# Second attention: exponentials and the expert rows' copy ahead of the keys' spread in ScalarE's order

## What was changed

In ScalarE's order of the second attention the four exponentials now follow the copy of the maxima, the expert rows' copy follows them, and then come the two spreads, keys and queries, of the next iteration. In the kernel before the order was maxima, keys' spread, expert rows' copy, exponentials, queries' spread.

```diff
                         if on(0):
                             maxima_copied(i)
+                            for r in range(UNITS):
+                                exps(i, r)
+                        if on(-3):
+                            rows_copied(old)
                         if on(1):
                             spread(nx, Kbd, Kt, "kbd")
-                        if on(-3):
-                            rows_copied(old)
-                        if on(0):
-                            for r in range(UNITS):
-                                exps(i, r)
-                        if on(1):
                             spread(nx, Qbd, Qt, "qbd")
```

## The computation

```python
Q = (query @ Wq + bq).reshape(B, T, H, hd).transpose(0, 2, 1, 3)
K = (key @ Wk + bk).reshape(B, -1, H, hd).transpose(0, 2, 1, 3)
V = (value @ Wv + bv).reshape(B, -1, H, hd).transpose(0, 2, 1, 3)
Q = Q * cos + _rotate_half(Q) * sin
K = K * cos + _rotate_half(K) * sin
scores = jnp.einsum('bhtd,bhsd->bhts', Q, K) / jnp.sqrt(jnp.asarray(hd, Q.dtype))
attn = jax.nn.softmax(scores, axis=-1)
context = jnp.einsum('bhts,bhsd->bhtd', attn, V)
...
x = x + _L1_xattn_ref(_layernorm(x, axis=-1), ctx_1024, ctx_1024, ...)
x = x + _L1_ffn_ref(_layernorm(x, axis=-1), ...)   # router: softmax(xf @ gate_w.T), top 2 of 8
```

## Baseline

| what | before |
|---|---|
| median of 3 runs | 1711.58 us |
| the profiled execution, its time | 1712.07 us |
| the profiled execution, its span | 1710.3 us |
| mean granted TensorE clock | 0.922 |
| PE busy | 1356.0 us (79%) |
| VectorE (DVE) busy | 1167.0 us (68%) |
| GpSimd (POOL) busy | 1091.2 us (64%) |
| ScalarE (ACT) busy | 960.5 us (56%) |
| reduction of the scores (L611) in the second attention, first and last start | 870.3 and 1239.3 us |

### Its profile

How to read it: one execution, slowest core, us unless ns; L and a number is a source line. 1 busy time by engine, 2 the same in 40 slices (tenths; PEclk the granted TensorE clock), 3 DMA queues, 4 the chain that set the end, 5 groups by cost and what they waited for, 6 DMA issues and landing times. The chain is left out here.

```text
span 1710.3 us, 55809 instructions
## 1 busy us (share of the span) xinstructions
PE 1356.0 (79%) x19662; PEld 1039.1 (61%) x19663; DVE 1167.0 (68%) x3338; ACT 960.5 (56%) x2450; POOL 1091.2 (64%) x1338
## 2 busy tenths in 40 slices
PE   5999999639577777777358888888834999999784
PEld 3677777414477666767236666666622777877563
DVE  5788888789577777777358988998867223222175
ACT  2688888536355555554057777877826444444342
POOL 3678878400477777776477777777111777777773
PEclk9999999869899999999679999999965999999987
DMA  4311111000144444443224222222000212121184
GB/s 140 109 46 46 43 40 47 18 7 1 41 104 110 104 111 104 108 106 102 62 57 167 69 65 64 72 69 62 27 13 8 55 54 55 54 55 54 53 239 134
DMA packets 128801, 122.83 MB, mean 72 GB/s; under 512 B 27675, under 2 KB 113723, under 8 KB 127931
## 3 DMA queue, kind: packets, MB, share of 16 engines
q0 software_dynamic: 26624, 56.35, 13.2%
q1 hardware_dynamic: 101886, 64.47, 12.3%
q10 hardware_dynamic: 192, 0.67, 0.1%
HBM read 80.24 MB, written 41.18 MB: 71 GB/s over the span
## 5 line engine op out<-in xcount | busy, mean ns | idle before, releaser
L1576 POOL DMA_INDIRECT arena<-expert_rows,token_of_slot x432 | 416.1, 963 | 283.6 <-issue 222.1
L431 POOL DMA_INDIRECT arena<-slot_results,slot x256 | 250.1, 977 | 104.1 <-issue 74.8
L1811 POOL DMA_INDIRECT token_results<-arena,slot x144 | 141.1, 980 | 53.6 <-issue 44.0
L1900 PE MATMUL quad<-W,arena 128*128 x432 | 154.0, 466 | 0.9 <-ACT arena L1958 0.9
L457 POOL TENSOR_TENSOR arena<-arena,fixed 128x1024 f32<-128x1024 f32 x64 | 122.6, 1917 | 48.3 <-ACT arena L757 46.3
L749 ACT ACTIVATE arena<-quad 128x512 f32<-128x512 f32 x256 | 131.7, 601 | 12.9 <-PE quad L985 12.9
L1914 PEld LDWEIGHTS bank<-W,arena 128*128 128x128 f32 (+1 forms) x864 | 115.1, 192 | 38.0 <-issue 30.6
L1619 PE MATMUL quad<-fixed,arena 128*128 128x128 f32 x288 | 48.0, 290 | 101.9 <-DMA arena<-expert_rows,token_of_slot 101.9
L1967 DVE TENSOR_TENSOR arena<-bank,arena 128x352 f32<-128x352 f32 x72 | 37.7, 524 | 127.8 <-ACT arena L1946 127.8
L1914 PE MATMUL bank<-W,arena 128*128 (+1 forms) x864 | 121.3, 277 | 1.8 <-ACT arena L1953 1.8
L841 ACT ACTIVATE arena<-X,arena 128x128 f32 (+1 forms) x128 | 56.7, 498 | 113.6 <-POOL arena L452 113.6
(11 more groups left out here) (238 smaller groups left out, 3780.3 us busy)
## 6 DMA issues: line engine op xcount, KB each, us to landing
slot_results<-arena SPq DMA_DIRECT2D x72, 256.0 KB
arena<-in_ctx_t SPq DMA_DIRECT2D x64, 128.0 KB, 2.1
expert_rows<-arena SPq DMA_DIRECT2D x64, 128.0 KB
arena<-token_results SPq DMA_DIRECT2D x32, 256.0 KB, 3.8
arena<-expert_rows,token_of_slot POOLq DMA_INDIRECT x432, 2.6
W<-in_w SPq DMA_DIRECT2D x4, 1032.0 KB
X<-in_x SPq DMA_DIRECT2D x32, 128.0 KB, 2.2
arena<-slot_results,slot POOLq DMA_INDIRECT x256
```

The costliest lines, as they stand in the source:

```text
L431: nc.gpsimd.indirect_dma_start(out=gb[i.par][:, to:to + D], out_offset=None, in_=ys, in_offset=bass.IndirectOffsetOnAxis(ap=slot[:, at, k: ...
L1576: nc.gpsimd.indirect_dma_start(out=XE[n % R][:, c * ROW:(c + 1) * ROW], out_offset=None, in_=ts, in_offset=bass.IndirectOffsetOnAxis(ap=to ...
L1811: nc.gpsimd.indirect_dma_start(out=yt[half], out_offset=bass.IndirectOffsetOnAxis(ap=row_of_slot[:, at:at + 1], axis=0), in_=YE[n % 4][:, ...
L1900: last = nc.tensor.matmul(H_[2 * r + u][:, 0:F1], XT[i.par][:, c * P:(c + 1) * P], W1a[:, bass.ds(x_e, 1), u * F1:(u + 1) * F1], start=Tru ...
```

## A guess before measuring

A loop through TensorE was to bound the second attention: 2.84 + 2.06 + 0.38 + 0.14 + 6.95 = 12.37, about 12.2 us against 11.65; some 0.5 us over some 28 iterations, about 14 us, gives 1726 us, range 1713 to 1740.

## Timing with the edit

Run time went up by 2.1%.

The kernel became slower: 1747.72 us (median of 4 runs, 1745.69 to 1751.08) against 1711.33 us (median of 4 runs of the kernel before), a ratio of 1.0207 with a 95% interval of 1.0175 to 1.024. The forecast was 1726 us with a range of 1713 to 1740: the direction was right, the size less than half of what came, and the time lies above the range.

What follows compares the result with a forecast made beforehand.

Steps and rivals of the forecast that it cites:

- GpSimd set the pace before: Second attention, kernel before: GpSimd issues gathers back to back and sets the iteration of about 11.65 us; ScalarE has some 2 us slack.
- a loop through the gate: Second attention: maxima transposition, products, exponentials, copy, gate and back to the transposition, 12.37 us, about 12.2 with an early first exponential.
- Its first part: Transposition to the end of the maxima products 2.84 us at the least, exponentials 2.06, copy 0.38, 0.14 to the gate.
- Its second part: From the gate through logits, output, inputs, scores, values and projections on TensorE to the next transposition: 6.95 us.
- 6.95 us back: TensorE's time from the gate up to the next maxima transposition, read from one iteration of the kernel before.
- waits in the 6.95 us might close up: The stretch from gate to next transposition may hold waits that vanish, helping the loop fall under 11.65 us.
- The sum of about 14 us: Total loss in the second attention: some 0.5 us per iteration in some 28 of 32 iterations.
- the keys' spread need not be early: ScalarE, second attention: the next scores start after the spread instead of after the exponentials, at about the same distance.
- The strongest way to the other side: Waits close up and early exponentials free the scores' banks at lower clock: near 1702 us; faster by over 0.5%: 0.07.

## Afterwards

### Why the prediction was wrong

The main cause of the measured outcome: since the change TensorE stands 1.7 us before the gate (its matmul on the copied expert rows) in every iteration of the second attention, because ScalarE's copy of these rows now sits behind the exponentials; behind that wait TensorE runs the scores and the values' products of most iterations at the lower of its two clock levels, 1.2 and 2.4 GHz. The granted clock between 940 and 1180 us, the steady stretch, is 0.89, against 0.97 before. In 15 of the 18 iterations there the scores take 1.66 to 2.09 us, in the other three 1.12, and from gate to gate the 15 need 13.1 us and more, the three 11.62 to 11.81. Six extra matmuls of 128 columns, whose results nothing reads, in that wait held the clock at 1.00 and brought the kernel from 1.0207 of the time before to 1.0074, about 23 us; the same six with 8 columns each left the clock at 0.89 and the time at 1.0212. The remaining 0.74%, about 13 us, is what stays with the clock held; it fits the longer loop through the engines, but no run isolates that loop.

- **That GpSimd set the pace before** was right: from 1100.55 to 1111.81 us it went through one iteration's work with gathers 1.25 us apart and no wait for another engine. Afterwards it waited for VectorE, 31.9 us in 17 times in the steady stretch.
- **That a loop through the gate would set the pace** was right. In one iteration of the kernel after the copy ended at 1104.19 and the gate began at 1104.34, and TensorE's wait for the copy rose from 4.7 to 30.9 us in the steady stretch of 240 us.
- **Its first part**, from the maxima's transposition to the gate, was forecast at 5.2 us and measured 5.16 (1099.18 to 1104.34). Inside, the exponentials began with the end of the maxima products (1101.86 and 1101.87) and not 0.2 us ahead of it; but the products were done 2.69 us after the transposition's start and not 2.84, and the copy overlaps the last exponential by 0.14 us, which together gave that back.
- **Its second part**, from the gate back to the next transposition, is the step that failed: "6.95 us back" was read from an iteration at the full clock and taken over as fixed. In the kernel after it is 8.01 to 8.25 us in 15 of the 18 iterations of the steady stretch. In the one from 1104.34 to 1112.59 us, 8.25, the scores (2.05 us, against 1.28 in the iteration that was read) and the values' products (1.88 against 1.16) take 1.5 us longer together, and 0.2 us of it came back since the scores no longer wait for the exponentials. With the clock held by the six wide matmuls it is again 6.95 us (1088.15 to 1095.10) in one iteration and 6.71 in the next. So the length was good for the clock at which it was read, and the change took that clock away. The prediction had said that waits in the 6.95 us might close up, and that was true: in the three iterations at the full clock it is 6.53 to 6.57 us. By the prediction's own sum the gate starts 2.4 us after the maxima products' end, against 0.93 in the kernel before (1104.83 to 1105.76), and it put no price on that idle time.
- **The sum of about 14 us**, for an iteration that goes from 11.65 to 12.2 us, had no term for the clock. With the six wide matmuls the kernel was 0.74% or some 13 us slower, which is close to it, but in part by luck. The iteration before was 11.44 us where it ran evenly (ten intervals from 1042 to 1156 us), not 11.65: it alternates between 11.66 and 11.23 (reductions at 1098.64, 1110.30 and 1121.53), and the one that was read is the longer. With the six wide matmuls it was some 12.06 us where it ran evenly, and 12.26 over the whole stage, against 11.90 before. And the wide matmuls hold the clock at 1.00 in the steady stretch, where the kernel before had 0.97. Four iterations of the kernel before need 8.4 to 9.0 us from the gate to the next transposition where 6.9 is usual, so by estimate the wide matmuls also win some 6 us that the change never cost, and the new order at the clock of before would cost nearly 20 us. The three iterations of the kernel after that ran at the full clock point lower: they are 0.2 to 0.4 us above 11.44, which makes some 8 us in 28 iterations. How much the longer loop costs without the clock stays open between these estimates.
- **That the keys' spread need not be early** held in the kernel after, where TensorE's waits show none for it, but only with the gate this late: with the copy ahead of the exponentials and the spread behind them, TensorE waited 18.4 us for the spread in the same stretch, and the kernel took 1.019 of the time before. That run had no wait for the copy to speak of at the gate, but ScalarE stood 39.7 us in the stretch before the copy itself, for the turned expert rows; bringing the copy forward alone gained nothing clear of noise. With the keys' spread first and the copy behind the exponentials, the gate waited 2.5 us, the clock was 0.86 and the kernel took 1.0403 of the time before.
- **The strongest way to the other side**, a gain to 1702 us because early exponentials help where the clock is low, did not come: the new order made the lower clock more frequent.

The granted clock fell to 0.89 in a stretch in which TensorE's longest wait for another engine was 1.8 us. The Trainium skill, "TensorE: Matmul & The Clock Gate", section "HAM oscillation — how this bites in real kernels", describes a kernel whose TensorE starts every tile of its loop at the lower clock because a DMA wait of some 3 to 5 us stands between the bursts of matmuls. The trace after agrees with the pattern, a recurring wait and slow matmuls behind it, but not with the length: 1.7 us and twelve short passes in its place both went with 0.89, and the measurement decides.

### What to carry to other kernels

A duration of TensorE read from a profile belongs to the clock that was granted there. When a change moves a wait of TensorE or makes it longer, ask what the matmuls behind it cost at the lower level, and add that as a term of its own, here 23 us beside the 13 us that stayed with the clock held. To see whether an observed loss is clock or dependence, fill the new wait with dummy matmuls, wide ones and narrow ones, and look at the granted clock beside the time. The remainder is only as good as the clock of the kernel that it is compared with: the same filler in the kernel before, which was not run, would have made the split sharper.

In an in-order engine, work that ran while its neighbour computed something (here the keys' spread, beneath the maxima products) costs nothing where it is. Moving the work that waits for that neighbour in front of it opens a gap of that length, even on an engine that is busy only 56% of the span, if another engine's list waits behind it.

### What the runs showed of the hardware

- With a wait of 1.7 us before the gate in iterations of 13 us, the granted clock was 0.89 and not 0.97, and it showed in matmuls that start about 1.8 us after the wait's end, in 15 of 18 iterations. With two waits of about 1.05 us each it was 0.90.
- A wait of that length isn't needed for it: with twelve passes of 8 columns in the wait, 1.40 us, and 0.46 us of wait left, the clock was 0.89 as well; with twelve of 128 columns, 1.50 us, it was 1.00.
- The busy share of TensorE in the profile does not follow the clock: with the narrow matmuls it was busy 225.27 of 240 us at a clock of 0.89, in the kernel before 207.95 us at 0.97, with the wide matmuls 220.60 us at 1.00.
- Back to back, with a 128x128 stationary operand, f32 matmuls of 8 columns took nearly as long as those of 128: 1.40 and 1.50 us for twelve passes, in every iteration of the two runs.
